# Expert rows in one layout for all blocks, routing weights spread by TensorE, and causal score blocks behind the gated stage

## What was changed

It does four things. The hidden rows are padded from 170 to 176 per expert, and each block of 128 rows holds 16 rows of each of the 8 experts. All 11 blocks then need the same 128 rows of routing weights, which four TensorE transposes and one copy of ScalarE make; the DRAM tensors and their transfers go. The ranking keeps its comparisons in one zero-filled tile and counts them with two reductions. No `attend` step is planned within the gated stage any more.

```diff
+ROWS = P // NE
+HM = -(-EHID // ROWS)
+HIDDEN = HM * P
 def pick_experts(dve, chain, b, ranked):
+    earlier = no_less[:, :, NE:NE * NE].rearrange("p t (g e) -> p t e g", e=NE)
+    later = no_less[:, :, 0:NE * (NE + 1)].rearrange("p t (g e) -> p t e g", e=NE + 1)[:, :, 0:NE, :]
+    chain.then(dve.tensor_reduce(ahead[:], earlier, AX.X, ALU.add))
+    chain.then(dve.tensor_reduce(behind[:], later, AX.X, ALU.add))
     chain.ready()
+    chain.then(dve.tensor_tensor(ahead[:], ahead[:], behind[:], ALU.subtract))
+    chain.ready()
+    chain.then(dve.scalar_tensor_tensor(out=prob[:], in0=ahead[:], scalar=0.0, in1=prob[:], op0=ALU.is_lt, op1=ALU.mult))
...
+    dve.tensor_tensor(b["turned"][:].rearrange("p t (e r) -> p t e r", r=ROWS), bcast(prob[:], 3, ROWS), bcast(bcast(top[:], 2, NE), 3, ROWS), ALU.mult).then_inc(ranked, 1)
-def count_experts(dve, chain, b, gaps):
-    for gap in gaps:
-        for count, part_of in ((b["ahead"], slice(gap, NE)), (b["behind"], slice(0, NE - gap))):
-            chain.then(dve.tensor_tensor(count[:, :, part_of], count[:, :, part_of], b["no_less"][:, gap - 1, :, 0:NE - gap], ALU.add))
-        chain.ready()
+def spread_over_rows(pe, out, turned, ident):
+    for t in range(CT):
+        last = pe.transpose(out[:, t * P:(t + 1) * P], turned[:, t, :], ident[:])
+    return last
-IN_GATED = 2
-LAG, TOGETHER = (1, 2), (2, 3)
+LAG, TOGETHER = 2, 3
+ALL_BANKS = PROB_BANKS + LATE_BANKS
...
-    units = [(k, step) for k in range(IN_GATED) for step in block_steps(k)]
-        if units and not 6 <= t % PAIRS < 8 and t > shifted.get(BLOCKS[units[0][0]][-1], ALL_PAIRS) and \
-                free >= sum(step[0] in TURNED for step in units[0][1]):
-            jobs[t] += units.pop(0)[1]
...
-    chain = [[summed, add_y], [stats], [split, ("experts_in",)], [], [], [], [], [], [rows], [], [projected],
+    chain = [[summed, add_y], [stats], [split, ("experts_in",)], [], [], [], [], [], [], [], [], [], [], [rows], [], [projected],
              [("last_rope", last)], [], [], [], [], [keys], [queries]]
-    blocks = {k: block_steps(k) for k in range(IN_GATED, len(BLOCKS))}
+    blocks = {k: block_steps(k) for k in range(len(BLOCKS))}
...
             def take_weights(n):
                 wait_ready(act, ("weights", n))
-                act.activation(keep.wT[:], bank(("weights", n))[0:NE * CT, 0:P], ACT.Copy).then_inc(taken_by_act, 1)
+                act.wait_ge(pairs_summed, ALL_PAIRS)
+                act.activation(routing[:, n, :], bank(("weights", n)), ACT.Copy).then_inc(taken_by_act, 1)
-            def expert_down():
-                ...
-ROWS_AT, ROUTE_AT, RANK_AT, WEIGHTS_AT = 2, 3, (4, 5, 6, 7), 9
+ROWS_AT, ROUTE_AT, RANK_AT, WEIGHTS_AT = 2, 3, (4, 5, 6), 7
...
-            sp.dma_start(keep.routed[LAST].rearrange("e (t p) -> (e t) p", p=P), keep.wT[:]).then_inc(routed_stored, 16)
-            sp.wait_ge(routed_stored, 16)
-            for k in range(HM):
-                for e, first, end in routing_rows(k):
-                    sp.dma_start(spread_rows[LAST][k][first:end, :],
-                                 keep.routed[LAST][e, :].partition_broadcast(end - first)).then_inc(spread_in[k], 16)
...
                 if n == LAST:
-                    dve.wait_ge(spread_in[k], 16 * len(routing_rows(k)))
+                    wait_taken(dve, TURN["weights", LAST])
-                dve.tensor_tensor(part[0:rows, g % SLOTS, :], pB[0:rows, g % B_BANKS, :], spread_rows[n][k][0:rows, :],
+                dve.tensor_tensor(part[:, g % SLOTS, :], pB[:, g % B_BANKS, :], routing[:, n, :],
                                   ALU.mult).then_inc(part_made, 1)
```

More of the change, by code:

```diff
@@ L49 @@
 NE, TOPK, EHID = 8, 2, 170
-HIDDEN = NE * EHID
-HM = -(-HIDDEN // P)
+ROWS = P // NE
+HM = -(-EHID // ROWS)
+HIDDEN = HM * P
+DOWN = HM * C
 HALVES = OWN // CT
@@ L428, with clear_comparisons @@
 QUERY_PLACES = ((0, 3, 5), (1, 4), (2,))
+COMPARED = NE * (NE - 1) + 2 * NE
+def clear_comparisons(eng, chain, b):
+    chain.then(eng.memset(b["no_less"][:], 0.0))
+    chain.ready()
+    chain.then(eng.tensor_copy(b["no_less"][:, :, 0:NE], bcast(b["limit"][:], 1, CT)))
+    chain.ready()
 def compare_experts(dve, chain, b):
@@ L440, in compare_experts @@
     for gap in range(1, NE):
-        chain.then(dve.tensor_tensor(no_less[:, gap - 1, :, 0:NE - gap], prob[:, :, 0:NE - gap], prob[:, :, gap:NE], ALU.is_ge))
-    for count in (b["ahead"], b["behind"]):
-        chain.then(dve.memset(count[:], 0.0))
+        first = gap * (NE + 1)
+        chain.then(dve.tensor_tensor(no_less[:, :, first:first + NE - gap], prob[:, :, 0:NE - gap], prob[:, :, gap:NE], ALU.is_ge))
     chain.ready()
-def count_experts(dve, chain, b, gaps):
-    for gap in gaps:
-        for count, part_of in ((b["ahead"], slice(gap, NE)), (b["behind"], slice(0, NE - gap))):
-            chain.then(dve.tensor_tensor(count[:, :, part_of], count[:, :, part_of], b["no_less"][:, gap - 1, :, 0:NE - gap], ALU.add))
-        chain.ready()
-def pick_experts(dve, chain, b, ranked):
-    prob, ahead, top = b["prob"], b["ahead"], b["top"]
-    chain.then(dve.tensor_tensor(ahead[:], ahead[:], b["behind"][:], ALU.subtract))
+def pick_experts(dve, chain, b, ranked):
+    prob, ahead, behind, top, no_less = (b[name] for name in ("prob", "ahead", "behind", "top", "no_less"))
+    earlier = no_less[:, :, NE:NE * NE].rearrange("p t (g e) -> p t e g", e=NE)
+    later = no_less[:, :, 0:NE * (NE + 1)].rearrange("p t (g e) -> p t e g", e=NE + 1)[:, :, 0:NE, :]
+    chain.then(dve.tensor_reduce(ahead[:], earlier, AX.X, ALU.add))
+    chain.then(dve.tensor_reduce(behind[:], later, AX.X, ALU.add))
     chain.ready()
-    chain.then(dve.tensor_tensor(ahead[:], ahead[:], bcast(b["limit"][:], 1, CT), ALU.is_lt))
+    chain.then(dve.tensor_tensor(ahead[:], ahead[:], behind[:], ALU.subtract))
     chain.ready()
-    chain.then(dve.tensor_tensor(prob[:], prob[:], ahead[:], ALU.mult))
+    chain.then(dve.scalar_tensor_tensor(out=prob[:], in0=ahead[:], scalar=0.0, in1=prob[:], op0=ALU.is_lt, op1=ALU.mult))
     chain.ready()
@@ L505 @@
 BLOCK_OF = [next(k for k, tiles in enumerate(BLOCKS) if j in tiles) for j in range(OWN)]
-IN_GATED = 2
+ROUTED_IN = 2
 TURNS_IN_PAIR = 3
@@ L549, in block_steps @@
 def block_steps(k):
-    U, lag, batch = len(units_of(k)), LAG[k >= IN_GATED], TOGETHER[k >= IN_GATED]
+    U = len(units_of(k))
     steps, first = [], 0
-    for u in range(U + lag):
+    for u in range(U + LAG):
         step = [("attend", k, u, i) for i in range(banks_of(k, u))] if u < U else []
-        end = u - lag + 1
-        if end == U or end > first and end % batch == 0:
+        end = u - LAG + 1
+        if end == U or end > first and end % TOGETHER == 0:
             step += [("weigh_causal", k, n) for n in range(first, end)]
@@ L611, in attention_plan @@
     raws = [step for j in range(OWN - 1) for step in raw_steps(j)]
-    units = [(k, step) for k in range(IN_GATED) for step in block_steps(k)]
-    shifted = {}
     for t in range(ALL_PAIRS):
@@ L624, in attention_plan @@
             jobs[t].append(raws.pop(0))
-            shifted[j] = t + PEAK_PAIRS
-            jobs[shifted[j]].append(raws.pop(0))
-        if units and not 6 <= t % PAIRS < 8 and t > shifted.get(BLOCKS[units[0][0]][-1], ALL_PAIRS) and \
-                free >= sum(step[0] in TURNED for step in units[0][1]):
-            jobs[t] += units.pop(0)[1]
+            jobs[t + PEAK_PAIRS].append(raws.pop(0))
     plan = opening
@@ L649, in attention_plan @@
     summed, add_y, stats, split, rows, projected, rope, keys, queries = (step for _, step in key_steps(last))
-    chain = [[summed, add_y], [stats], [split, ("experts_in",)], [], [], [], [], [], [rows], [], [projected],
+    chain = [[summed, add_y], [stats], [split, ("experts_in",)], [], [], [], [], [], [], [], [], [], [], [rows], [], [projected],
              [("last_rope", last)], [], [], [], [], [keys], [queries]]
-    blocks = {k: block_steps(k) for k in range(IN_GATED, len(BLOCKS))}
+    blocks = {k: block_steps(k) for k in range(len(BLOCKS))}
     for at, step in ((9, ("square", 0)), (10, ("sums", 0)), (11, ("flat_inverse", 0)), (12, ("split", 2 * CHUNKS)),
                      (18, ("rows", 2 * CHUNKS)), (19, ("route", 0)), (21, ("margin", 0)), (22, ("exponentials", 0))):
-        blocks[IN_GATED][at].append(step)
+        blocks[ROUTED_IN][at].append(step)
     for i in range(2 * EXPERT_PIECES):
@@ L660, in attention_plan @@
         blocks[k][at].append(("expert_split", *divmod(i, EXPERT_PIECES)))
-    blocks[final][EXPERT_PIECES].append(("expert_down",))
-    units += [(k, step) for k in range(IN_GATED, final) for step in blocks[k]]
+    units = [(k, step) for k in range(final) for step in blocks[k]]
     raws += raw_steps(last)
@@ L688, in attention_plan @@
                         plan.append(("rank", 0))
-                        waiting += [(RANK_UNITS, ("weights", 0)), (RANK_UNITS, ("spread", 0))]
+                        waiting.append((RANK_UNITS, ("weights", 0)))
```

(109 more changed lines are left out.)

## What the kernel has to compute

```python
# 1. token embedding: silu and spline projections -> h
# 2. gated attention on xn, the normalised layernorm(h), all 4096 x 4096 scores
uv = silu(xn @ W_uv + b_uv);  u, v, base = split(uv)          # 128 wide each
q, k = base * gamma[0] + beta[0], base * gamma[1] + beta[1]
attn = square(relu(q @ k.T / sqrt(128)))
h = h + (u * (attn @ v)) @ W_o + b_o
# 3. transformer block: causal attention (4 heads of 16), then a mixture of experts
x = x + softmax(mask(q @ k.T / 4)) @ v @ wo.T
probs = softmax(rmsnorm(x) @ router_w.T)                      # 8 experts
weights = top-2 of probs, divided by their sum
for e in range(8):                                            # 170 hidden rows each
    out += weights[:, e:e+1] * ((silu(flat @ w1[e].T) * (flat @ w3[e].T)) @ w2[e].T)
```

## Baseline

| | |
|---|---|
| median of 3 runs | 656.16 us (651.82 to 657.08) |
| profiled execution | 656.7 us, span 654.9 us on core 6 |
| TensorE, busy share of the span | 91% (595.4 us) |
| VectorE | 71% (465.3 us) |
| ScalarE | 67% (439.9 us) |
| GpSimd | 46% (304.4 us) |
| exponentials of causal scores, `at.probs` | 88, mean 597 ns |
| pass of ScalarE over one pair | 1,026 ns and 1,061 ns |
| `over.spread<-routed`, issue to landing | 4.2 to 5.2 us |

### Profiler output for the unedited kernel

How to read it: one execution, slowest core, us unless ns; L and a number is a source line. 1 busy time by engine, 2 the same in 40 slices (tenths; PEclk the granted TensorE clock), 3 DMA queues, 4 the chain that set the end, 5 groups by cost and what they waited for, 6 DMA issues and landing times. The chain is left out here.

```text
span 654.9 us, 10108 instructions; the slowest of 8 cores (646.8 to 654.9 us)
## 1 busy us (share of the span) xinstructions
PE 595.4 (91%) x3490; PEld 419.5 (64%) x3490; DVE 465.3 (71%) x760; ACT 439.9 (67%) x558; POOL 304.4 (46%) x536
## 2 busy tenths in 40 slices
PE   3588999999999999989999999999999889978777
PEld 0256777888877777756677776667665444555543
DVE  1757879866867687677568978776887586860855
ACT  4554776677777777787667677777665566777522
POOL 0246657765545743850742285064334408070545
PEclk9866999999999999999999999999999989999899
DMA  8100001000000000000000000000004000024033
GB/s 161 35 1 2 2 0 22 2 0 1 1 1 2 1 1 1 1 1 0 2 2 1 0 2 0 2 2 1 0 2 122 2 1 2 2 48 127 1 98 91
DMA packets 9234, 12.03 MB, mean 18 GB/s; under 512 B 4458, under 2 KB 5290, under 8 KB 9162
## 3 DMA queue, kind: packets, MB, share of 16 engines
q1 hardware_dynamic: 8176, 10.78, 7.0%
q0 software_dynamic: 784, 0.34, 0.4%
q10 hardware_dynamic: 224, 0.26, 0.2%
HBM read 11.42 MB, written 0.29 MB: 18 GB/s over the span
## 5 line engine op out<-in xcount | busy, mean ns | idle before, releaser
L1242 ACT ACTIVATE ga.attn<-at.banks 128x1024 f32<-128x1024 f32 x128 | 131.4, 1026 | 118.3 <-PE at.banks L975 100.7
L1539 DVE TENSOR_TENSOR over.attn_lo<-ga.attn,ga.attn_hi 128x1024 fp32r<-128x1024 f32 x128 | 164.1, 1282 | 4.1
L1567 DVE TENSOR_REDUCE at.peaks<-at.banks 128x1 f32<-128x512 f32 x144 | 95.2, 686 | 68.3 <-PE at.banks L1038 49.4
L1244 ACT ACTIVATE ga.attn<-ga.attn 128x1024 f32<-128x1024 f32 x128 | 135.8, 1061 | 4.1
L973 PE MATMUL at.banks<-ga.qhi,ga.khi 128*128 128x512 f32 x256 | 112.3, 439 | 0.9 <-DVE ga.klo L1525 0.7
L987 PE MATMUL at.banks<-ga.attn_hi,ga.Vhi 128*128 128x512 f32 x256 | 109.5, 428 | 0.0
L975 PE MATMUL at.banks<-ga.qhi,ga.klo 128*128 128x512 f32 x256 | 102.9, 402 | 0.0
L974 PE MATMUL at.banks<-ga.qlo,ga.khi 128*128 128x512 f32 x256 | 102.8, 401 | 0.0
L1535 DVE CAST ga.attn_hi<-ga.attn 128x1024 fp32r<-128x1024 f32 x128 | 97.9, 765 | 6.3 <-ACT ga.attn L1244 6.0
L988 PE MATMUL at.banks<-ga.attn_hi,ga.Vlo 128*128 128x512 f32 x256 | 101.1, 395 | 0.0
L991 PE MATMUL at.banks<-over.attn_lo,ga.Vhi 128*128 128x512 f32 x256 | 79.4, 391 | 0.0
(11 more groups left out here) (268 smaller groups left out, 891.3 us busy)
## 6 DMA issues: line engine op xcount, KB each, us to landing
over.spread<-routed SPq DMA_DIRECT2D x12, 160.0 KB, 4.2
tok.x<-x SPq DMA_DIRECT2D x7, 256.0 KB, 8.7
over.spread<-routed SPq DMA_DIRECT2D x6, 256.0 KB, 5.2
over.spread<-routed SPq DMA_DIRECT2D x4, 224.0 KB
over.w1raw<-w SPq DMA_DIRECT2D x2, 340.0 KB, 4.7
over.w3raw<-w SPq DMA_DIRECT2D x2, 340.0 KB, 6.6
over.spread<-routed SPq DMA_DIRECT2D x10, 64.0 KB
over.down<-w SPq DMA_DIRECT2D x1, 576.0 KB, 7.7
```

The source lines that it names most:

```text
L1242: act.activation(attn[:, i % SLOTS, :], both, ACT.Relu).then_inc(relu_made, 1)
L1244: act.activation(attn[:, i % SLOTS, :], attn[:, i % SLOTS, :], ACT.Square).then_inc(squared, 1)
L1539: dve.tensor_tensor(attn_lo[:, i % SLOTS, :], attn[:, i % SLOTS, :], attn_hi[:, i % SLOTS, :].bitcast(F32), ALU.subtract).then_inc(lo_made, 1)
L1567: dve.tensor_reduce(peaks[:, h, c:c + 1], bank(step), AX.X, ALU.max).then_inc(taken_by_dve, 1)
```

## Expected

TensorE was taken as the gated stage's limit; gated -13, late +9 (12 less 3 absorbed) and expert -3.5 us summed to -7.5 us, giving 648.7 us, range 641 to 656 us.

## On the chip

New time over old: 0.970, so faster.

The changed kernel runs in 0.970 of the time of before, interval 0.9635 to 0.9766, about 19.6 us less. Its profiled execution took 633.4 us, where before took 656.7 us. (Its plain median, 660.62 us, does not show the gain, because in two of its four timed executions, left out of the ratio, the cores of one die had a granted clock of 0.81 to 0.88 and took 684 and 699 us.)

A forecast was written before the change was run, and what follows sets the result against it.

The forecast's parts named there:

- forecast -13 us: Gated stage: 24 banks at 0.5 us leave, ending it 12 us earlier, plus 1 us of saved table-switch stalls.
- The count: Gated stage: 4 + 8 + 10 exponentials up to 450 us and two just before its end, 24 in all.
- The price of a bank: Gated stage: 0.5 us a bank, from 20 banks taking 10 us of TensorE and ScalarE where nothing else runs.
- The stalls: Gated stage: ScalarE no longer switches its function table for the moved blocks, put at 1 us more saved.
- forecast +9 us: Late stage: the 24 moved banks cost 12 us again, of which 3 us are absorbed.
- The mechanism: Late stage: moved units fill gaps in the last tile's chain and ranking loses fourteen small additions; 3 us absorbed.
- The fear that the late stage would be tied by its waits: Late stage: moved units add 0.83 us a bank, 20 us in all, and push back the last tile's chain; 660 us.
- forecast -3.5 us: Expert stage: shorter by 3.5 us without the routing weights' DRAM round trip and with ranking reductions placed earlier.
- The terms that the forecast named: Expert stage: 1.44 us spread-block wait goes, about 1.5 us off the ranking wait, 0.3 us back for transposes and copy.
- some stall around it: Expert stage: unsized stall around TensorE's transpose that waits for the ranking, expected to shrink with the earlier reductions.

## Looking back

### Why the kernel became faster, and where the prediction was wrong

The direction was right, the size was not: forecast 648.7 us (641 to 656), 7.5 us less; measured 0.970 of the time, 19.6 us less, some 635 us. The main cause of the outcome is the move of 26 banks of causal scores out of the gated stage. With the move alone the kernel ran in 0.9735 of the time (17.4 us less); with the new layout and ranking alone in 0.9931 (4.5 us less).

**The gated stage, forecast -13 us, measured -22.8 us (442.0 to 419.2 us): this is the step that failed.** The prediction said "20 banks take 10 us of both TensorE and ScalarE, 0.5 us a bank", counted 24 banks and added 1 us for table switches. Three sizes in it were off; they make 1.0, 2.6 and 6.2 us of the 9.8 us that it fell short.
- The count: 26 banks lay in the stage, since it ended at 504 us and the count stopped at 500.
- The price of a bank: 0.5 us was read in the last stretch of the late stage, where nothing else runs. In the gated stage TensorE was busy 15.6 us less without the banks, 0.6 us a bank or 2.6 us more for the 26. Longer matmuls do not explain it: a bank of two tiles has weighing matmuls of 256 columns (385 ns, 277 ns for the 128 columns of the last stretch), but half as many of them (112 weighing matmuls stood here for 26 banks, 168 in that stretch for 20). Four transposes of the output of group 0 stood here too. With the exponentials replaced by Copy and every matmul kept, TensorE was busy 1.1 us less: that fits the stalls, since a matmul before a stall is counted busy to its end (0.39 us for 512 columns) and one in a flow only until the next begins (0.23 us). What makes up the other 1.5 us stays open.
- The stalls: TensorE's idle time fell by 7.2 us, where the forecast had put 1 us without a row. ScalarE loaded a function table nine times for these banks, 1,283 ns each. With the exponentials replaced by Copy, so that no table was loaded, the stage became 4.9 us shorter, 3.8 us of it idle time. The loads in ScalarE's rows before, core 0, gated stage (count, then busy us, mean ns):

```profile
L1284 ACT ACT_TABLE_LOAD x5 | 6.4, 1283 | 0.1
L1228 ACT ACT_TABLE_LOAD x4 | 5.1, 1283 | 0.1
```

Here is one such place in ScalarE's timeline before, core 0 (start, us, instruction, idle before it):

```profile
280.80 1.06 ACT L1244 ACTIVATE ga.attn<-ga.attn 128x1024 f32<-128x1024 f32 x1
281.88 1.28 ACT L1284 ACT_TABLE_LOAD   x1
283.17 0.60 ACT L1284 ACTIVATE at.probs<-at.banks 128x512 f32<-128x512 f32 x1
283.67 1.02 ACT L1242 ACTIVATE ga.attn<-at.banks 128x1024 f32<-128x1024 f32 x1
284.72 1.06 ACT L1244 ACTIVATE ga.attn<-ga.attn 128x1024 f32<-128x1024 f32 x1
285.69 0.58 ACT L1284 ACTIVATE at.probs<-at.banks 128x512 f32<-128x512 f32 x1
```

and TensorE at the same time:

```profile
283.12 0.27 PE L1068 MATMUL at.banks<-at.masks,parts.ident 128*128 128x256 bf16 x1
283.82 0.39 PE L1038 MATMUL at.banks<-at.KT,at.QT 107*128 107x512 bf16 x1 [0.42 <-ACT at.probs L1284]
...
286.32 0.39 PE L1064 MATMUL at.banks<-at.QT,at.KT 107*128 107x512 bf16 x1 [0.72 <-ACT at.probs L1284]
```

The table load and the first exponential stand between the passes of two pairs. The matmul at 283.82 us needs the bank that this exponential is to free, and TensorE, which is the limit of the stage, stands still for 0.42 us. The second stall, 0.72 us, ends with an exponential that has no load right before it and stands behind a pass of the pair; waits of this kind stayed without the loads, 2.3 us in all, and are gone with the banks. A ScalarE that is busy only 72% of the stage (320.68 of 443.90 us) still costs time by when it answers. What was saved by busy time and idle time, 15.6 + 7.2, is the whole of the 22.8 us.

The Trainium skill (page "ScalarE: Activation LUTs", section "What ACT_TABLE_LOAD costs") gives about 1283 ns for the load and about 1380 ns of drain for each switch to a different set. The trace agrees on the first. It shows no drain: the load above begins 0.02 us after the pass before it ends, and the exponential starts 0.01 us after the load. Here the measurement decides.

**The late stage, forecast +9 us, measured +5.0 us (102.5 to 107.5 us).** The mechanism was right, that the moved banks fill idle time and the ranking gets shorter, but its size was put at 3 us. TensorE's idle time fell from 14.1 to 7.6 us (medians of the cores) while its busy time rose from 88.7 to 100.0 us. The move alone made the stage 6.3 us longer; the new layout and ranking alone made it 1.2 us shorter. With 23 banks left out of the changed kernel the stage became only 6.4 us shorter, 0.28 us a bank against 0.5 us in a stretch that TensorE and ScalarE fill. Two of TensorE's waits in this stage before, core 0:

```profile
PE at.banks L1038 <- DVE at.y L1582: 1.8, 1, 1.8
PE at.banks L1123 <- DVE keep.turned L471: 1.8, 1, 1.8
```

The first is a wait within the causal blocks and is gone with the move; the second is the wait for the ranking of the first half and is gone with the new ranking alone. The clock plays a small part. TensorE and its clock on core 0 before, while the last tile's rope ran on VectorE:

```profile
520.00:530.00 10.00, 7.76 (x53) 3.71 (x52) 8.61 (x30) 7.09 (x14) 0.00 (x0) 0.85 0.01 2
```

and after, in the same phase:

```profile
495.00:505.00 10.00, 9.51 (x93) 4.94 (x92) 8.10 (x27) 7.90 (x16) 0.00 (x0) 1.00 0.00 0
```

The granted clock of 0.85 is a mixture of its two levels, 2.4 and 1.2 GHz. It fell after TensorE had waited 1.8 us for VectorE, but not everywhere: cores 1, 2, 3, 5 and 7 had the same wait of 1.8 us and kept a clock of 1.00 in this phase (515 to 535 us). Their late stage took 102.2 to 102.5 us, that of cores 0, 4 and 6, where the clock fell, 103.5 to 103.6 us, and TensorE was not idle for longer on the five (13.3 to 14.2 us) than on the three (14.1 us). So the fall cost some 1.2 us where it came, and the 6.5 us of idle time are not its doing. The fear that the late stage would be tied by its waits, at 0.83 us a bank and 20 us in all, did not come true (its mean before was 0.87 us, 102.5 us for 118 banks; the moved ones added 6.3 us for 26).

**The expert stage, forecast -3.5 us, measured -3.6 us (47.5 to 43.9 us).** TensorE's idle time fell from 10.4 to 7.2 us, and to 7.1 us with the new layout and ranking alone, where the stage took 45.3 us. TensorE's wait for the ranking fell from 2.1 to 0.3 us (1.5 of 2.1 was forecast), the wait for the spread rows of the second half (1.44 us on core 6) went, and the padding of the last block from 80 to 128 rows cost TensorE nothing that shows (0.39 to 0.40 us a matmul with either). The round trip through DRAM took 6.6 us on core 6 from its first transfer to the first product, and most of it was hidden behind TensorE's work, as forecast. The terms that the forecast named come to 2.6 us; the other 0.9 us was put to "some stall around it" without a row, and on cores with a like clock (0.94 before, 0.93 in the changed kernel) the stage became 3.2 us shorter (47.0 to 43.7 us), so that the close fit of 3.5 and 3.6 us is partly luck. Half of the DMA traffic went too (12.03 to 6.24 MB); what that gave by itself was not tried.

### What to carry to other kernels

Price a piece of filler work in the stage that it leaves and in the stage that it enters, each by that stage's own rows: here the same 26 banks cost 22.8 us in a stage whose limiting engine had hardly any idle time, and 6.3 us, by the run with the move alone, in one whose limiting engine was idle for 14 us. Count what goes with it, the table loads of ScalarE and the small steps at its end, and look for the stalls that it causes on the limiting engine, not only for its own busy time. A transfer is worth the idle time of the limiting engine at its end, not its own duration.

### What the runs showed of the hardware

The expert stage's length varies between cores with the same instructions, and by the granted clock. In the changed kernel, core 0 took 47.0 us and core 1 43.6 us (window, length, busy us of PE, PEld, DVE, ACT, POOL, clock, DMA):

```profile
584.60:631.60 47.00, 40.13 (x156) 24.04 (x156) 28.79 (x67) 19.36 (x32) 23.18 (x17) 0.86 0.03 6
```

```profile
586.10:629.70 43.60, 36.32 (x156) 22.27 (x156) 29.03 (x67) 19.40 (x32) 23.32 (x17) 0.93 0.03 7
```

So a difference of 2 or 3 us in this stage between two kernels is no more than the two levels of the clock make between two cores, and the 3.6 us above are a difference of medians of eight cores: four cores before had 0.78 to 0.92 in this stage, and those with a like clock (0.94 before, 0.93 after) give 3.2 us. On both of these cores the clock falls where the attention stage ends, where TensorE does little for some 5 us. On core 0 it falls a second time, after TensorE has waited 2.72 us for ScalarE's silu: from 597.3 to 604 us the granted clock is 0.50 there and 1.00 on core 1, though that core had waited 2.80 us. The Trainium skill (page "TensorE: Matmul & The Clock Gate", section "Part 1: The HAM clock gate") says that the clock is gated by how busy the engine has been; the trace agrees, with a granted clock of 0.95 on core 0 between 575 and 584.6 us, where TensorE was busy 5.46 of 9.6 us, and of 0.68 in the ten microseconds from 580 us.
